# Cross-attention on one core: roots of the last batch moved, last value projection split, three products of zeros left out

### Which function is being tuned?

```python
qh = _split_heads(layer_norm(q, ln_q_g, ln_q_b) @ w_q.T)
kh = _split_heads(layer_norm(k, ln_k_g, ln_k_b) @ w_k.T)
vh = _split_heads(layer_norm(v, ln_v_g, ln_v_b) @ w_v.T)
scores = einsum('bhqp,bhkp->bhqk', qh, kh) / sqrt(16)
attn = softmax(scores, axis=-1)
ctx = einsum('bhqk,bhkp->bhqp', attn, vh)
out = q + ctx.transpose(0, 2, 1, 3).reshape(b, q_l, 256) @ w_fc.T + b_fc
```

### What was edited?

On ScalarE the two roots of batch 3 stand right behind the last copy of batch 2's transposed rows, ahead of the copies `first_parts(2, (0, 1))`, and no longer behind them; on VectorE `inverse_std` of batch 3 stands ahead of `rest_of(2, 0)`. On TensorE the last value projection `values(3, 1)` is made in two halves, one behind score tile 0 and one behind score tile 1; score tile 0 waits for one subtraction less. ScalarE copies that projection out behind the exponentials of tiles 0 and 1. The three matrix products of zeros between the first scores (`warm_up`) are gone, and the wait that they held stands at the first value product. Some tiles of the first unit have other banks.

```diff
--- before.py
+++ after.py
@@ -40,10 +40,10 @@
 ALL = TILES * UNITS * B
 LEAD = 2 * TILES
 WOVEN = UNITS * B - LEAD // TILES
-SCORE_BANK = ((3, 6, 0, 3, 2, 4, 3, 2, 3, 4, 6, 6, 3, 4, 3, 0),
+SCORE_BANK = ((6, 0, 3, 2, 4, 3, 2, 4, 2, 3, 6, 6, 3, 4, 3, 0),
               (2, 6, 3, 2, 6, 0, 6, 0, 5, 1, 5, 6, 4, 2, 5, 6),
               (6, 2, 1, 2, 6, 1, 3, 2, 5, 0, 5, 4, 6, 5, 4, 6))
-MAX_BANK = ((5, 1, 0, 6, 5, 0, 1, 2, 5, 0, 1, 2, 6, 5, 1, 4),
+MAX_BANK = ((5, 1, 0, 6, 5, 0, 1, 4, 5, 0, 1, 2, 6, 5, 1, 4),
             (5, 0, 1, 4, 5, 2, 1, 4, 3, 2, 0, 3, 1, 0, 3, 4),
             (4, 5, 0, 3, 5, 4, 6, 1, 4, 1, 2, 3, 0, 2, 1, 3))
 MAX_PLACE = ((0, 8, 1, 9, 2, 3, 10, 11, 12, 4, 13, 5, 14, 6, 15, 7),
@@ -52,7 +52,7 @@
 MAX_GROUP = (((0, 1), (1, 2), (3, 2), (5, 2), (7, 1), (8, 1), (9, 2), (11, 1), (12, 2), (14, 1), (15, 1)),
              ((0, 1), (1, 2), (3, 1), (4, 1), (5, 2), (7, 2), (9, 1), (10, 1), (11, 1), (12, 2), (14, 1), (15, 1)),
              ((0, 2), (2, 1), (3, 1), (4, 2), (6, 1), (7, 1), (8, 1), (9, 2), (11, 1), (12, 1), (13, 2), (15, 1)))
-ROWS_BANK = (4, 6, 6)
+ROWS_BANK = (3, 6, 6)
 ROWS_AT = (8, 9, 9, 8)
 FIRST_OUT = 8
 WOVEN_OUTS = WOVEN - FIRST_OUT
@@ -565,13 +565,16 @@
             transposed(0, 2)
             first_parts(0, (1,))
             for i in range(B - 1):
-                sqrt_var(i + 1)
+                if i < 2:
+                    sqrt_var(i + 1)
                 first_parts(i, (2, 3))
                 values(i, 0)
                 transposed(i + 1, 0)
                 values(i, 1)
                 transposed(i + 1, 1)
                 transposed(i + 1, 2)
+                if i == 1:
+                    sqrt_var(B - 1)
                 first_parts(i + 1, (0, 1))
 
             nc.scalar.activation(warm[:, :], eps[:, :], ACT.Exp).then_inc(s_warm, 1)
@@ -598,11 +601,12 @@
             max_rows(0, mt_first)
             first_parts(B - 1, (2, 3))
             values(B - 1, 0)
-            values(B - 1, 1)
             for m in range(ALL):
                 u, q = m // TILES, m // G
                 if m % TILES == rows_at(u) and u + 1 < UNITS * B:
                     max_rows(u + 1, mt_ps[rows_bank(u + 1)])
+                if m == 2:
+                    values(B - 1, 1)
                 act.wait_ge(s_st, m + 1)
                 if m % G == 0 and q >= 4:
                     act.wait_ge(s_pv, q - 3)
@@ -713,9 +717,9 @@
             max_pair(1)
             statistics(3, 1)
             max_pair(2)
-            rest_of(2, 0)
             dve.wait_ge(s_sd, 2 * 2 + 4)
             inverse_std(slice(0, 2 * T), 4 * 2 + 8)
+            rest_of(2, 0)
             normalise(3, 0)
             max_pair(3)
             rest_of(2, 1)
@@ -806,15 +810,17 @@
                 if own[-1] == FT - 1:
                     r.then_inc(s_prj, 1)
 
-            def values(b, k):
-                pe.wait_ge(s_tev, 6 * b + 6)
-                wait_first(pe, ("v", b, k))
-                for h in range(2):
+            def values(b, k, own=(0, 1)):
+                if own[0] == 0:
+                    pe.wait_ge(s_tev, 6 * b + 6)
+                    wait_first(pe, ("v", b, k))
+                for h in own:
                     for f in range(FT):
                         r = nc.tensor.matmul(bank[BANK["v", b, k]][:, bass.ts(h, DM)],
                                              lnT[:, 2, f, bass.ts(2 * k + h, P)], w_sb["v"][:, f, :],
                                              start=(f == 0), stop=(f == FT - 1))
-                r.then_inc(s_vprj, 1)
+                if own[-1] == 1:
+                    r.then_inc(s_vprj, 1)
 
             def max_tile(n):
 
@@ -872,6 +878,8 @@
                         pe.wait_ge(s_turn, u - UNITS * LAST)
                     elif u:
                         pe.wait_ge(s_oev, u)
+                    else:
+                        pe.wait_ge(s_vev, 2 * B)
                 pe.wait_ge(s_exp, G * (q + 1))
                 for j in range(G):
                     last = nc.tensor.matmul(pv_ps[32 * j:32 * j + 32, :], v_st[:, g, t, j, :], probs[:, q % 4, j, :],
@@ -898,10 +906,6 @@
                                                 w_last[:, half, :], start=(half == 0), stop=(half == 1))
                 last.then_inc(s_fc, 1)
 
-            def warm_up():
-                pe.wait_ge(s_vev, 2 * B)
-                nc.tensor.matmul(pv_ps, heat[:, 0:P], heat[:, :], start=True, stop=True)
-
             def first_unit():
 
                 u = 0
@@ -912,12 +916,7 @@
                 def maximum(k):
                     max_tile(LEAD + k)
 
-                score(0)
-                warm_up()
-                score(1)
-                warm_up()
                 score(2)
-                warm_up()
                 maximum(0)
                 score(3)
                 score(4)
@@ -1114,10 +1113,14 @@
             max_two(13)
             values(3, 0)
             max_two(14)
-            values(3, 1)
             max_two(15)
+            pe.wait_ge(s_rest, 4 * B - 1)
+            score_tile(0)
+            values(3, 1, (0,))
+            pe.wait_ge(s_rest, 4 * B)
+            score_tile(1)
+            values(3, 1, (1,))
             pe.wait_ge(s_vones, 1)
-            pe.wait_ge(s_rest, 4 * B)
             pe.wait_ge(s_vev, 2 * B - 1)
             first_unit()
             for u in range(1, FIRST_OUT):
```

### Where does the old version spend its time?

How to read it: one execution, slowest core, us unless ns; L and a number is a source line. 1 busy time by engine, 2 the same in 40 slices (tenths; PEclk the granted TensorE clock), 3 DMA queues, 4 the chain that set the end, 5 groups by cost and what they waited for, 6 DMA issues and landing times.

```text
span 243.8 us, 4162 instructions
## 1 busy us (share of the span) xinstructions
PE 235.3 (97%) x1319; PEld 108.8 (45%) x1319; DVE 204.0 (84%) x346; ACT 178.3 (73%) x351; POOL 49.8 (20%) x111
## 2 busy tenths in 40 slices
PE   7999999899998999999999998999999999999985
PEld 2458473463543444343444343434434344433344
DVE  4899896997759999999999998998999999890243
ACT  2376646257367889898898986989898898979630
POOL 2000000011020202206013335521526323062000
PEclk9999999999999999999999999999999999999999
DMA  6988599484580427325253455733437361033104
GB/s 167 341 180 332 159 308 360 177 269 115 198 211 4 131 81 206 113 93 152 88 158 100 113 154 134 194 93 110 122 91 198 114 172 26 9 89 133 44 0 172
DMA packets 26219, 36.02 MB, mean 148 GB/s; under 512 B 4390, under 2 KB 12838, under 8 KB 26198
## 3 DMA queue, kind: packets, MB, share of 16 engines
q1 hardware_dynamic: 26198, 35.77, 49.6%
HBM read 21.53 MB, written 13.73 MB: 145 GB/s over the span
## 4 chain that ended last, share of the span: by engine, by line
PE 76%; DVE 9%; DMA 5%; SPq 4%; ACT 2%; issue 1%; ACTq 0%; DVEq 0%
PE ps L877 26%; PE ps L862 18%; PE ps L835 18%; PE ps L894 5%; SPq L322 3%; PE ps L804 3%; DMA q_rows<-parts 3%; PE ps L814 2%; DVE xn L654 2%; DVE stats L627 2%; DVE parts L662 1%; PE ps L897 1%; DVE neg_max L670 1%; ACT probs L609 1%; DMA k_rows<-parts 1%
## 5 line engine op out<-in xcount | busy, mean ns | idle before, releaser
L609 ACT ACTIVATE probs<-ps 128x512 f32<-128x512 f32 x256 | 134.7, 603 | 21.9 <-PE ps L862 20.8
L684 DVE TENSOR_REDUCE neg_max<-ps 128x1 f32<-128x512 f32 (+1 forms) x167 | 134.2, 864 | 9.2 <-PE ps L835 7.1
L835 PE MATMUL ps<-ks,qs 48*128 48x512 f32 x256 | 75.9, 451 | 2.5 <-DVE neg_max L684 1.5
L862 PE MATMUL ps<-qs,ks 51*128 51x512 f32 x256 | 71.1, 432 | 0.1
L877 PE MATMUL ps<-probs,v_st 128*32 128x512 f32 x512 | 68.2, 604 | 1.2 <-ACT probs L609 0.9
L835 PEld LDWEIGHTS ps<-ks,qs 48*128 48x128 f32 x256 | 34.4, 184 | 46.5 <-ACT probs L609 15.8
L862 PEld LDWEIGHTS ps<-qs,ks 51*128 51x128 f32 x256 | 35.4, 184 | 19.8 <-ACT probs L609 12.6
L461 POOL TENSOR_TENSOR m_parts<-neg_max,zeros 128x16 bf16<-128x16 f32 x16 | 3.5, 221 | 159.9 <-DVE neg_max L684 85.6
L670 DVE TENSOR_REDUCE neg_max<-ps 128x2 f32<-128x1024 f32 x16 | 19.3, 1217 | 4.8 <-PE ps L835 4.8
L538 ACT ACTIVATE lnT<-ps,lnc 128x512 f32<-128x512 f32 x24 | 16.9, 775 | 7.3 <-PE ps L793 7.3
L877 PEld LDWEIGHTS ps<-probs,v_st 128*32 128x32 f32 x512 | 10.2, 108 | 22.8 <-issue 19.5
(11 more groups left out here) (54 smaller groups left out, 145.5 us busy)
## 6 DMA issues: line engine op xcount, KB each, us to landing
q_rows<-parts SPq DMA_DIRECT2D x8, 512.0 KB, 3.8
k_rows<-parts SPq DMA_DIRECT2D x8, 512.0 KB, 3.3
qs<-q_rows SPq DMA_DIRECT2D x32, 128.0 KB, 2.7
ks<-k_rows SPq DMA_DIRECT2D x32, 128.0 KB, 3.0
unit_out<-o_sb SPq DMA_DIRECT2D x12, 256.0 KB, 2.7
cin<-context SPq DMA_DIRECT2D x4, 512.0 KB, 6.9
qs<-q_rows SPq DMA_DIRECT2D x32, 64.0 KB, 2.6
ks<-k_rows SPq DMA_DIRECT2D x32, 64.0 KB, 3.0
```

What stands on the lines that cost most here:

```text
L609: nc.scalar.activation(probs[:, q % 4, m % G, :], bank[score_bank(m)], ACT.Exp, scale=SCALE)\
L684: nc.vector.tensor_reduce(dst, src, AX.X, ALU.max, negate=True).then_inc(s_red, 1)
L835: r = nc.tensor.matmul(bank[max_bank(n)], qs[own, g, c, bass.ts(t, P)], ks[own, g, c, :], start=True, stop=True)
L862: nc.tensor.matmul(bank[score_bank(m)], ks[own, g, j // 2, bass.ts(t, P)], qs[own, g, j // 2, :], start=True, stop=True).then_inc(s_st, 1)
```

### How fast was the old version?

| | before |
|---|---|
| median of 3 runs | 246.03 us (245.02 to 246.13) |
| profiled execution, own time | 245.69 us |
| its span in the trace | 243.8 us |
| TensorE (PE) busy | 235.3 us, 97% |
| VectorE (DVE) busy | 204.0 us, 84% |
| ScalarE (ACT) busy | 178.3 us, 73% |
| GpSimd (POOL) busy | 49.8 us, 20% |
| share of the chain that ended last | PE 76%, DVE 9%, DMA 5%, SP's queue 4%, ACT 2% |

### What was expected?

TensorE was taken to bound the kernel where the change acts. Its two waits (1.2 us) plus the products of zeros (1.03 us) less 0.1 us gave 2.1 us saved, so 243.9 us, range 242.8 to 245.2 us.

### What happened to the run time?

New time over old: 0.9899, so faster.

The changed kernel took 243.0 us (median of 4, 242.97 to 243.42), the kernel before in the same session 245.91 us (245.02 to 246.13). The ratio is 0.9899, with a 95% interval from 0.9869 to 0.9929: faster by 0.7 to 1.3%. The forecast was 243.9 us, 242.8 to 245.2 us.

What follows compares the result with a forecast made beforehand.

Steps and rivals of the forecast that it cites:

- The roots, and who waits for them: First stage: roots fit ahead of ScalarE's two DMA-bound copies, refinement fills 0.83 us idle; VectorE gets about 1.76 us ahead.
- Its size: First stage: TensorE can gain only its two waits on VectorE, 0.92 + 0.27 = 1.2 us.
- The tail: Between first scores: removing products of zeros saves 1.03 us, less 0.1 us; halved projection costs the same as whole.
- a new wait: First scores: score tile 5 now waits for the exponential of tile 2; 0.1 us taken off.
- The kept lead: Attention behind the first scores: TensorE's, 97% busy, so it should keep the time won before; no size of its own.
- The way to the other side: First unit: new banks cause four exponential waits; with the copy 3.0 us lost, 2.2 saved, 246.8 us; slower given 0.04.
- the first term: First stage: the 1.2 us TensorE was to gain from its two waits on VectorE, 0.92 and 0.27 us.

### Why was the prediction right?

**The main cause.** The change takes two delays in series off TensorE. In the first stage the roots of the last batch stood on ScalarE behind two copies that wait for DMA writes, and VectorE's refinement, and with it TensorE, waited for them: worth 1.6 us in the trace that was predicted from. Between the first scores three products of zeros go, and the last value projection stands in their place in two halves, so that the wait for VectorE which they had covered does not come: worth 0.97 us. Together they are the 2.6 us by which the span shrank, from 243.8 to 241.2 us; by the times the change gave 0.9899 (0.9869 to 0.9929) in one session and 0.9916 (0.9887 to 0.9945) in another.

**The roots, and who waits for them: right.** The prediction put the roots behind a DMA by way of the copies, and saw that 0.83 us of VectorE's idle time would take the refinement. In the trace after, the refinement starts at 40.11 instead of 42.60 us. With the roots and the refinement alone moved the kernel took 244.5 us, 0.9971 of before (0.9947 to 0.9995), and although the writes landed 0.4 us later in its trace than in the first one of before, TensorE no longer waited at 45.1 us. That the wait hung on the write was tested from the other side: with two unrelated loads moved out of the write's way, and the lists of all compute engines as before, the refinement of the kernel before started 1.15 us earlier and TensorE lost the largest of its waits too, with a time of 244.61 us, 0.9977 of before (0.9953 to 1.0001). Which of the two moves, ScalarE's or VectorE's, does how much was not tested. The Trainium skill, Perfetto Trace Analysis, section Tensor Engine Instruction, calls ScalarE and VectorE strict first-in first-out; the trace agrees, since in the kernel before the roots, whose variances were ready at 39.0 us, ran at 42.09 us, behind the copies.

**Its size: too small.** The prediction added the two idle times that TensorE's timeline printed, 0.92 + 0.27 = 1.2 us. It was 1.6 us. From start to start the first place cost 0.99 us (43.14 to 46.04 before, 43.19 to 45.10 after), the second 0.43 (48.83 to 50.19, now 47.90 to 48.83), and a third, printed without any idle time, 0.31: four maximum tiles that took 0.97 us to the next instruction and now take 0.66. The last of those waited for VectorE's seventh pair, which ended at 52.47 us; after the change 0.14 us of this came back one step later. This third gain hung on the landing: with the roots and the refinement alone moved, and the writes landing late, VectorE's seventh pair ended 0.46 us later than after the whole change, the four tiles took 0.96 us, and the first part was worth 1.44 us. The same section of the Trainium skill says that the profiler's end of a TensorE instruction is an estimate from its size; the trace agrees, as instructions printed 1.09 us long follow one another after 0.93 us, and an idle time counted from such an end is too short.

**That the gain depends on when the write lands: not seen.** The kernel before has not one span but several: with the second of the two copies starting at 41.60 us it was 243.8, with 40.77 us it was 243.0. Against that second trace the first part is worth only 0.82 us, by the start of the next-to-last pair of maximum tiles ahead of the first scores (65.15 before, 64.33 us after). There the forecast's 1.2 us would have been too much: whether the term is too small or too large depends on the landing, and the trace it was read from had a late one. The prediction took 246.03 us as the base, the median of three executions; the medians of the kernel before in four sets of runs lay between 245.25 and 245.91 us, and single executions went from 244.39 to 247.81. Two traces tie 0.83 us of landing to 0.8 us of span, but their executions took 245.69 and 245.6 us, so the scatter of the times has another part outside the span; it and the upper end were not traced and stay open.

**The tail: right in size.** Forecast 1.03 us for the products of zeros less 0.1 us for a new wait, 0.93 us; measured 0.97. The wait was there, 0.28 us before score tile 5 for the exponential of tile 2. The halved projection was to cost the same as the whole: from start to start it took 1.06 + 1.06 = 2.12 us instead of 1.93. What made good for both was not in the sum. The projection, halved behind the first scores, lets the last two pairs of maximum tiles stand together: TensorE makes them in 0.57 us instead of 0.43 + 0.34, VectorE reduces them back to back, done at 67.26 us, and the next maximum tile at 68.15 us need not wait. With the zeros left out alone, TensorE ran into a wait of 0.95 us for that reduction, and only 0.67 us were won up to that tile instead of 1.15. What the new banks have in this was not tested by themselves.

**The kept lead: right.** From the first value product to the end it is 170.4 to 170.6 us in every traced kernel with a full clock. The way to the other side, four waits for exponentials in the first unit, did not come: one wait of 0.28 us did.

The median came out 0.9 us below the forecast of 243.9 us, and only 0.2 us inside the lower end of its range: 0.4 us of it by the first term (1.6 instead of 1.2 us) and 0.1 us by the base (245.91 instead of 246.03 us in that session); the rest is within the scatter of the kernel before.

### What carries over to other kernels?

As here, short instructions that others wait for are better placed in their engine's list ahead of anything that waits for a DMA; the idle time of the next engine shows where they stand. When idle times of TensorE are added up, compare starts with starts at the same places: printed idle time missed 0.4 of 1.6 us here. Filler between dependent steps is better replaced with work that is due anyway than taken out, since the gap it covered may turn into a wait.

### What did the runs show of the hardware?

With the products of zeros taken out and nothing put in their place, TensorE's granted clock fell from full (2.4 GHz) to half (1.2 GHz), from about 72 to 82 us in the traced execution, and the mean clock was 0.979 in two of four executions, which took 248.3 and 248.6 us against 244.4 and 244.9 us of the others. Before the fall TensorE had made three scores, waited 0.95 us for VectorE, and was busy 1.53 and 1.52 of 2.00 us in two stretches. In none of the other traces did the clock fall there, the changed kernel's with its projection in that place among them, and in every other execution of any kernel the mean clock was 0.998 or more. That the thinner stretch is the cause was not tested further. The Trainium skill, TensorE: Matmul & The Clock Gate, section "What's actually happening", says that a hardware monitor sets the clock by how busy TensorE has recently been and that there are two levels; the trace agrees on the levels, 1.00 and 0.50 with 0.91 where a stretch spans a step.

A single DMA issue on SP's queue took 1.64 us in the first trace of the kernel before and 1.29 us in its second, where the others of that line take about 0.42 us, and all issues behind it came later by as much. It may be one reason for the late landing but cannot be the only one: with the roots and the refinement alone moved the writes were issued at 33.20 us, earlier than the 33.85 us of the second trace of before, and the first copy that waits for them still started later, at 40.74 against 39.53 us.
